# Two-layer decoder on one core: filler products, reordered scores and later masks in the prologue

### Which function is being tuned?

```python
# first sublayer, on the layer norm of x
q, k, v = ((x @ W).reshape(n, s, 16, 8) for W in (Wq, Wk, Wv))
attn = softmax(einsum('nqhd,nkhd->nqkh', q, k) / sqrt(8), axis=-2)   # over the keys
z = einsum('nqkh,nkhd->nqhd', attn, v).reshape(n, s, d) @ Wout
x = x + (layernorm(x) + z)
# then: cross attention, butterfly FFN;  fourth sublayer, 8 heads of 64:
gamma = sigmoid(decay_log)
S = gamma * S + outer(k_t, v_t);  z = gamma * z + k_t       # scan over t
y_t = (S . q_t) / (z . q_t + eps)      # as a mask: exp(gap * ln gamma) on scores
# then: autocorrelation attention and a mixture of 8 experts
```

### What does the change do?

Five things: (1) TensorE runs 76 products of `ident_b` with itself into bank 3 in five places of the prologue; (2) the scores of groups 2 and 3 of sequence 0, `scores(0, 1)`, go ahead of `fill(Q)`; (3) the wait for `ident_b` moves to the start of TensorE's program; (4) the eight masks of the linear attention are made two at a time at the end of passes 2, 4, 6 and 8; (5) ScalarE takes one exponential of a column of `neg_half` ahead of its first normalisation.

```diff
--- before.py
+++ after.py
@@ -133,6 +133,7 @@
         self.rden = sb("at_rden", [T, G * J])
         self.o = sb("at_o", [T, G * J, DH])
         self.mask = sb("at_mask", [D, J])
+        self.warm = sb("at_warm", [T, 1])
         self.neg_mean = sb("at_neg_mean", [T, B])
         self.shift = sb("at_shift", [T, B])
         self.w_out = [sb(f"at_w_out{i}", [D, D]) for i in range(2)]
@@ -485,6 +486,8 @@
         act.activation(lin.decay[:, :], lin.decay[:, :], ACT.Exp, scale=-1.0).then_inc(raised, 1)
         act.wait_ge(raised, 1)
         act.activation(lin.decay[:, :], lin.decay[:, :], ACT.Ln, bias=1.0).then_inc(raised, 1)
+        act.wait_ge(made, 4)
+        act.activation(m.warm[:, :], core.neg_half[:, 0:1], ACT.Exp)
         for s in range(Q):
             normalise(s)
         for r in range(Q):
@@ -493,11 +496,15 @@
             normalise(s)
         copy_round(Q)
         normalise(2 * Q)
-        act.wait_ge(decay_ready, 3)
-        act.wait_ge(lin_in, 48)
-        for h in range(H4):
-            act.activation(lin.mask[:, slot(h), :], lin.gap[:, :], ACT.Exp, scale=lin.decay[:, h:h + 1])\
-                .then_inc(raised, 1)
+
+        def decay_masks(first):
+            if first == 0:
+                act.wait_ge(decay_ready, 3)
+                act.wait_ge(lin_in, 48)
+            for h in (first, first + 1):
+                act.activation(lin.mask[:, slot(h), :], lin.gap[:, :], ACT.Exp, scale=lin.decay[:, h:h + 1])\
+                    .then_inc(raised, 1)
+
         def gelu(q, c):
             act.wait_ge(up_done, CH * q + c + 1)
             if q == 0 and c == 0:
@@ -515,6 +522,8 @@
                 copy_round(round_at[i])
             for s in norm_at.get(i, ()):
                 normalise(s)
+            if i % 2 == 0 and 2 <= i < 2 + H4:
+                decay_masks(i - 2)
             if i == V - 1:
                 act.wait_ge(down_turned, 1)
                 act.activation(f.down[:, :, :], bank_r[:, :].rearrange("p (c d) -> p c d", c=CH), ACT.Copy)\
@@ -788,15 +797,20 @@
                 mm.then_inc(down_done, 1)
 
         pe.wait_ge(ident_in, 16)
+        pe.wait_ge(made, 4)
+        spin(core, pe, bank_t[3], 40)
         fill(0)
         pe.wait_ge(proj_in, 48)
+        spin(core, pe, bank_t[3], 10)
         for r in range(1, Q):
             fill(r)
+        spin(core, pe, bank_t[3], 6)
         scores(0, 0)
+        spin(core, pe, bank_t[3], 10)
+        scores(0, 1)
+        spin(core, pe, bank_t[3], 10)
         fill(Q)
-        scores(0, 1)
         pe.wait_ge(copied, Q)
-        pe.wait_ge(made, 4)
         maxima(0, range(G))
         scores(1, 0)
         for i in range(V):
```

### What did one profiled run look like?

How to read it: one execution, slowest core, us unless ns; L and a number is a source line. 1 busy time by engine, 2 the same in 40 slices (tenths; PEclk the granted TensorE clock), 3 DMA queues, 4 the chain that set the end, 5 groups by cost and what they waited for, 6 DMA issues and landing times.

```text
span 515.2 us, 14138 instructions
## 1 busy us (share of the span) xinstructions
PE 444.8 (86%) x5878; PEld 357.7 (69%) x5878; DVE 345.7 (67%) x890; ACT 253.3 (49%) x545; POOL 212.8 (41%) x242
## 2 busy tenths in 40 slices
PE   1799999999999899899999999997985764999940
PEld 1467778888787676788888888895875653777620
DVE  5656667778878745477777778889764878653114
ACT  4766756766565533666656665453251000454510
POOL 3635668798991443224111112330241002757530
PEclk9899999999999999999999999998896785899995
DMA  7993051220000030040000000010340100234407
GB/s 220 374 368 101 3 164 45 85 84 3 3 3 3 1 109 1 1 98 3 3 1 1 3 2 2 3 42 0 126 122 22 67 2 12 64 100 134 124 28 243
DMA packets 26807, 35.66 MB, mean 69 GB/s; under 512 B 5292, under 2 KB 18808, under 8 KB 26488
## 3 DMA queue, kind: packets, MB, share of 16 engines
q1 hardware_dynamic: 23720, 30.48, 18.1%
q0 software_dynamic: 1280, 2.71, 2.0%
q10 hardware_dynamic: 1744, 1.58, 0.9%
HBM read 29.17 MB, written 5.58 MB: 67 GB/s over the span
## 4 chain that ended last, share of the span: by engine, by line
PE 70%; DVE 17%; issue 4%; ACT 4%; DMA 3%; POOL 1%; SPq 1%; DVEq 0%; ACTq 0%; POOLq 0%
PE bank L1422 9%; PE bank L704 5%; PE bank L2003 5%; PE bank L730 5%; PE bank L710 4%; PE bank L691 4%; PE bank L1466 3%; PE bank L1995 3%; PE bank L785 3%; PE bank L1453 3%; PE bank L1495 3%; PE bank L1485 3%; PE bank L773 2%; DVE at_nmax L554 2%; PE bank L154 2%
## 5 line engine op out<-in xcount | busy, mean ns | idle before, releaser
L554 DVE TENSOR_REDUCE at_nmax<-bank 128x4 bf16<-128x512 f32 x128 | 82.1, 683 | 30.4 <-PE bank L691 30.4
L473 ACT ACTIVATE at_p<-bank 128x512 f32<-128x512 f32 x128 | 70.3, 604 | 40.2 <-PE bank L710 40.2
L1278 POOL TENSOR_TENSOR li_yT<-li_yT,li_inv 128x512 f32<-128x512 f32 x16 | 20.3, 1269 | 91.0 <-DVE li_inv L1119 91.0
L704 PE MATMUL bank<-ident_b,at_nmax 128*128 128x128 bf16 x512 | 40.5, 223 | 0.8 <-ACT at_p L473 0.7
L1834 POOL DMA_INDIRECT mo_rows<-mo_table,mo_src_row x20 | 22.9, 1145 | 42.9 <-DVE mo_dst_row L2174 37.7
L704 PEld LDWEIGHTS bank<-ident_b,at_nmax 128*128 128x128 bf16 x512 | 32.0, 99 | 10.0 <-ACT at_p L473 7.6
L730 PE MATMUL bank<-at_p,at_v 128*32 128x128 f32 x1024 | 34.8, 276 | 1.6 <-issue 1.1
L2003 PE MATMUL bank<-mo_w,mo_h 128*128 128x128 f32 (+1 forms) x192 | 32.7, 291 | 0.3
L2003 PEld LDWEIGHTS bank<-mo_w,mo_h 128*128 128x128 f32 (+1 forms) x192 | 22.8, 168 | 11.9 <-issue 6.9
L730 PEld LDWEIGHTS bank<-at_p,at_v 128*32 128x32 f32 x1024 | 26.1, 109 | 5.8 <-issue 1.3
L154 PE MATMUL bank<-ident_b 128*128 128x128 bf16 x288 | 28.1, 269 | 1.4 <-DVE au_pick L1236 1.4
(11 more groups left out here) (286 smaller groups left out, 1171.2 us busy)
## 6 DMA issues: line engine op xcount, KB each, us to landing
fo_w<-in_up_stages SPq DMA_DIRECT2D x9, 512.0 KB, 8.6
fo_w<-in_down_stages SPq DMA_DIRECT2D x9, 512.0 KB, 4.5
at_k_ctx<-in_ctx_heads SPq DMA_DIRECT2D x1, 4096.0 KB, 22.8
mo_w<-in_L_ffn_W SPq DMA_DIRECT2D x16, 256.0 KB, 3.2
mo_planes<-mo_zeros SPq DMA_DIRECT2D x1, 2048.0 KB, 7.6
mo_table<-mo_n SPq DMA_DIRECT2D x1, 1088.0 KB, 4.0
x<-in_x SPq DMA_DIRECT2D x4, 256.0 KB, 3.3
au_ctx<-in_ctx SPq DMA_DIRECT2D x4, 256.0 KB, 3.2
```

The lines of the kernel that those rows point to most:

```text
L473: act.activation(m.p[:, s % 2, J * g:J * g + J, :], bank_t[g][:, :].rearrange("p (j t) -> p j t", j=J), ACT.Exp, scale=scale).then_inc(exp ...
L554: dve.tensor_reduce(m.nmax[:, s % 2, J * g:J * g + J], bank_s[g % 2][:, :].rearrange("p (j t) -> p j t", j=J), AX.X, ALU.max, negate=True) ...
L704: pe.matmul(bank_t[g][:, j * T:(j + 1) * T], m.nmax[:, s % 2, h:h + 1].to_broadcast([T, T]), core.ident_b[:, :], start=(j == 0), stop=Fals ...
```

### What were the times without the change?

| what | before |
|---|---|
| time, median of 3 runs | 519.99 us (517.31 to 522.89) |
| profiled execution, its own time | 517.0 us |
| its span | 515.2 us |
| mean granted TensorE clock | 0.939 |
| TensorE matmuls, busy | 444.8 us (86%) |
| VectorE / ScalarE / GpSimd busy | 345.7 / 253.3 / 212.8 us |
| chain that ended last, TensorE's share | 70% |
| TensorE idle ahead of the second turn at 18.76 us | 2.21 us, ended by ScalarE (at_n L445) |

### Did it help?

Change in run time: +0.78%.

| | before | with the change |
|---|---|---|
| median of 20 runs | 521.25 us | 522.40 us |
| all runs | 513.73 to 524.03 | 517.73 to 524.49 |
| profiled execution, its span | 515.2 us | 520.4 us |
| its mean granted clock | 0.939 | 0.925 |

The ratio of the change to before is 1.0078, 95% interval 1.0043 to 1.0112: slower by 0.4 to 1.1%. It compares only runs within 1.5% of each kernel's fastest, which leaves out the ten runs of the kernel before above 521.4 us and none of the change's, so it overstates the loss. Over all 20 runs the medians differ by 1.15 us and the means by 1.57 us (standard error 0.81); over 30 runs of the change and 67 further runs of the kernel before, those taken beside the experiments included, the means differ by 1.85 us (standard error 0.54). So the change is slower, by 1.2 to 1.9 us; 2.7 us faster was forecast.

What follows compares the result with a forecast made beforehand. After the prologue a nearly unbroken run of TensorE work was taken to bound the kernel. 519.99 - 2.4 (earlier exponentials) + 0.2, with the profiled execution of before at 517.0, gave 517.3 us, range 514.0 to 520.3.

Steps and rivals of the forecast that it cites:

- Whatever the prologue saves shifts that run whole: After the prologue: the nearly unbroken run of TensorE work, busy 90% or more, starts earlier by all the prologue saves.
- First exponentials 2.4 us earlier, 1.6 if the clock falls: Sequence 0, from 24.50 us before: start at 22.0 at full clock, near 22.9 at half clock; 2.4 us taken.
- The pause behind VectorE's zeroing: Prologue: VectorE zeroes at_v until 16.06 us, leaving TensorE without work from about 15.3 to 17.7; the clock may fall.
- Fillers ahead of the first scores gain almost nothing: Prologue: VectorE reads maxima only after zeroing at_v until 16.06 us, so these fillers gain almost nothing.
- Masks in passes 2, 4, 6, 8 cost at most 0.3 us: Attention passes: 0.61 us of masks per pass against 0.78 of idle ScalarE before its exponentials; at most 0.3 in all.
- The slower way: Attention passes: fillers' activity or moved work brings 6 us of half clock, giving 525.5 us; slower by over 1%, chance 0.05.
- The base: Whole kernel: starting time 519.99 us, with the profiled execution of before already at 517.0, used to reach 517.3.

Runs made afterwards that it cites:

- the tiny products: The changed kernel with its 76 fillers cut to 32 weight and 8 moving columns each, same 152 added instructions; median 520.06 us of 10 runs.

### Why was the prediction wrong?

The main cause of the measured outcome is the fillers' instructions. With them the kernel took 522.40 and 521.37 us, without them 516.43 and 517.90; in the means 4.5 us less (standard error 0.7). The rest of the change, reordered scores and moved masks without fillers, gains 2.7 us in the means (517.3 against 520.0 before), and 2.7 less 4.5 is, to the rounding, the 1.85 us by which the mean of the change lies above that of before. Counted as span times granted clock, which takes half clock out, the rest of the change gains 1.8 us (481.4 before, 479.6), and the fillers give back 3.1 (482.7). Another 1.3 us of the 4.5 (standard error 0.7) is half of the added time at half clock (74.6 us against 72.0).

Why they cost: TensorE's code comes in 16 KB blocks over the same DMA engines as the weights and keys. TensorE uses a block up in about 6.7 us (an estimate from 37 instructions per us between 30 and 40 us), but while loads of 170 to 440 GB/s were under way a block came every 9 to 10 us in the change. With 152 instructions more in the prologue TensorE reaches the end of a block sooner, and stands still in the middle of a group of products: 1.72 and 2.66 us in two executions of the change. 21 wide products with about the same activity brought span times granted clock down from 482.7 to 480.6 us; 76 products with almost no activity left it at 482.1; and with all fillers in place but the 4 MB of context keys and the 1.6 MB of weights and biases behind them loaded later it fell to 480.1, and the stop was gone. So most of the cost goes with the number of instructions and needs the bulk loads beside it; what later loads give a kernel without fillers was not run.

The stops that the profiles show are only part of the cost. They add up to 1.72, 3.13, 1.07 and 0.90 us in the four profiled executions with 76 small products in the prologue and the loads as they were, and to 1.08, 0.46, 1.09 and 0 us in four without: about 1 us more on average, of the 3.1. The feed forward's first table load came 2.1 us later on average (178.9 us in two executions of the change and one with the tiny products, 176.7 us in three without). Beside the stops a late copy of ScalarE in pass 18 has a part in that; the last 1 us of the 3.1 has no place in the traces.

Point by point:

- **"Whatever the prologue saves shifts that run whole", with no term for the 152 added instructions: this step failed.** The run of TensorE behind the prologue was taken as work alone, and the fillers, priced at nothing in the sum, cost 4.5 us. The kernel before already held a stop of 1.08 us in it, without a releaser, and a code block has its own time of arrival, which does not move with the work. In the execution that started its exponentials 3.04 us early, 2.5 us were gone 24 us later. Without fillers the kernel gained 2.7 us in the means, the very size forecast for the whole change, and that is in part luck: its first exponentials came 1.1 and 1.4 us earlier in two executions, not 2.4.
- **First exponentials 2.4 us earlier, 1.6 if the clock falls:** 1.16 with the fall and 3.04 without. The clock fell in seven of the eight profiled executions with the reordered scores. The pause behind VectorE's zeroing was foreseen, and the likelier branch was given too little weight. The length of the pause does not tell the two branches apart: the clock fell after 3.07 us of idle TensorE in the change, stayed at 1.00 after 2.60 us in the change run again, and fell after 1.38 us without fillers.
- **Fillers ahead of the first scores gain almost nothing:** right. Without any filler the first exponentials came at 23.41 us, with all of them at 23.34. The one execution that kept its clock, and started them at 21.46, had all fillers; one in two does not show that they helped it.
- **Masks in passes 2, 4, 6, 8 cost at most 0.3 us:** right; without fillers the exponentials start 1.66 us earlier than before in pass 5 and 1.64 in pass 18, so the passes with masks lost nothing.
- **The slower way, a stretch of half clock in the attention passes:** it came in one of three profiled executions with all fillers and the loads as they were, and cost 1.58 us there. It followed a stop of TensorE, which is neither of the causes that the prediction named (the fillers' activity, the moved work); that the stop caused it is not shown. The 525.5 us forecast for this way do not come out of its terms either: 3 us given back and 3 more lost on top of 517.3 make 523.3. The Trainium skill ("TensorE: Matmul & The Clock Gate", Part 1) says that a lack of activity puts TensorE to half its clock and activity releases it. The trace of the change agrees: granted clock 1.00 up to 46 us, 1.72 us idle from 43.3, then 0.50. The change run again does not show it: 2.66 us idle from 42.1, and 1.00 throughout.
- **The base:** 519.99 - 2.4 + 0.2 is 517.8, and the last 0.5 us was taken off because the profiled execution of before lay at 517.0. That execution was a low draw, 4.2 us under the median of 20 runs, so nothing was to be taken off. It spent 62.9 us at half clock where 73.6 is the mean; 3.3 us of the two profiles' difference behind the table load is of this kind. From the feed forward's table load to the end a second execution without fillers took 339.3 us, the change 339.9, before 336.6.

Open: where the last 1 us of the fillers' cost lies; why a copy of ScalarE in pass 18 costs 0.5 to 1.3 us in four of the five profiled executions with 152 more instructions in the prologue, and in none of the others (no cause stands in the traces); and how much of the 1.3 us of half clock belongs to the fillers, since time at half clock scatters by several microseconds from run to run.

### What carries over to other kernels?

An instruction that fills an idle slot is not free: it uses up code, and code is loaded over the DMA engines that this prologue keeps full. Fill with few long products rather than many short ones (21 of 512 columns took 4 to 5 us less than 76 of 128), and only where the pause is not bounded by another engine. A stop with no releaser in the middle of a group is worth a look at the instruction queue and at the bulk loads beside it; loading later what is needed late removed it here.

### What was not expected of the hardware?

- TensorE's code blocks came 9.1 and 10.0 us apart in the change, beside loads of 170 to 440 GB/s, and 6.8 and 7.0 us apart with the loads moved away (0 and 22 GB/s from 30 to 40 us), although a transfer took only 0.9 to 1.3 us in both. The load alone does not set the distance: in one execution without fillers in the prologue and with the loads in place, two blocks came 6.3 us apart. TensorE went on 1.2 to 1.5 us after a late block had landed, in all ten stops.
- The 16 products of the maxima took 1.91 us with 66 fillers ahead of a pause of 3.07 us, and 2.05 us with none and a pause of 2.21: in five of six profiled executions with fillers in the prologue the clock fell all the same, so fillers that run before a pause did not reliably keep the clock through it.
- The same kernel spreads over 10 us (513.7 to 524.0), most of it from the router stage, where the granted clock changes often (62.9 us at half clock in one whole execution, 73.6 in the mean). Comparing two single profiles there says nothing of a change in the prologue.
